# A decoder layer on one core: a new order of all steps, bulk loads behind the first stacks, two queues for them, and a third split tile

## The diff under test

1. ORDER is written anew for the whole kernel, with the same steps (cut below to the parts where each attention begins). The first scores now come before the last two projections of attention 1.
2. ScalarE's queue issued, in this order, rope and biases, the weights and bias of v, the second half of xT, the mask rows, the token ids, wo and a, X and bo. Now: rope and biases, mask rows, the weights and bias of v, half of the stacking DMAs of the first three projections (terms 1, 3, 5), with the second half of xT after the first of them, and wo and a when the third has landed. X, bo and the token ids are issued by SP's queue behind the maxima of the second batch.
3. GpSimd adds bo to X before it makes the expert masks, not after.
4. In attention 1 the split parts rotate over three tiles; the third lies over yT, so the first YT waits for the last stack. Projections of attention 1 wait for the one three back.
5. The first two gates (SILU) of the experts and the first two of the FFN wait until the values of the last batch of the attention before them have been weighed.

```diff
@@ -106,49 +106,46 @@
 
 
 ORDER = """
-    # attention 1: projections, and the maxima of the first batches
-    PROJ 0 0 k 0; PROJ 0 0 q 0; PROJ 0 0 q 1; V 0 0; PROJ 0 1 k 0; PROJ 0 1 q 0; V 0 1; S 0 0 0; S 0 0 1;
-    S 0 0 2; S 0 0 3; MAXT 0 0; S 0 1 0; S 0 1 1; PROJ 0 1 q 1;
-    # attention 1: the loop over groups
...
-    PROJ 1 0 q 0; HID moe 1 3; MULT moe 1 3; DOWN moe 1 2; PROJ 1 0 k 1; PROJ 1 0 q 1; DOWN moe 1 3;
-    RSTD ln2 1; V 1 0; S 1 0 0; S 1 0 1; NORM ln2 1; S 1 0 2; S 1 0 3; TR xn 1; S 1 1 0; MAXT 1 0; S 1 1 1;
-    RESIDUAL 0; PROJ 1 1 k 0; PROJ 1 1 q 0;
...
+    # attention 1
+    PROJ 0 0 k 0; PROJ 0 0 q 0; V 0 0; PROJ 0 0 q 1; PROJ 0 1 k 0; S 0 0 0; S 0 0 1; S 0 0 2; S 0 0 3; V 0 1;
+    MAXT 0 0; S 0 1 0; S 0 1 1; PROJ 0 1 q 0; PROJ 0 1 q 1; ST 0 0 0; ST 0 0 1; S 0 1 2; S 0 1 3; ST 0 0 2;
+    PV 0 0 0; MAXT 0 1; S 0 2 0; EVAC 0 0 0; PV 0 0 1; S 0 2 1; PV 0 0 2; S 0 2 2; S 0 2 3; TURN 0 0 0;
+    ST 0 0 3; MAXT 0 2; ST 0 1 0; PV 0 0 3; EVAC 0 0 1; S 0 3 0; ST 0 1 1; TURN 0 0 1; ST 0 1 2; PV 0 1 0;
...
+    # attention 2 begins
+    PROJ 1 0 k 0; RESIDUAL 0; WOA; PROJ 1 0 q 0; RSTD ln2 1; DOWN moe 1 3; PROJ 1 0 k 1; NORM ln2 1; V 1 0;
+    PROJ 1 0 q 1; TR xn 1; S 1 0 0; PROJ 1 1 k 0; S 1 0 1; PROJ 1 1 q 0; S 1 0 2; S 1 0 3; S 1 1 0; MAXT 1 0;
+    S 1 1 1; PROJ 1 1 k 1; S 1 1 2; PROJ 1 1 q 1;
...
@@ -184,14 +181,34 @@
 NTH, RING_AT, TAIL = count_steps()
 
 
+ATTN1_PROJ = sum(s[:2] == ("PROJ", 0) for s in PLAN)
+
+
 def step_at(kind, n):
 
     return [s for s in PLAN if s[0] == kind][n - 1]
 
 
+def split_before(step):
+
+    n = NTH[step]
+    back = 3 if step[1] == 0 else 2 if n > ATTN1_PROJ + 2 else 3
+    return step_at("PROJ", n - back) if n > back else None
+
+
 def rows_of(step):
 
     return KV_HEADS * HD if step[1] == 0 and step[3] == "k" else P
+
+
+SPQ, ACTQ = 0, 1
+
+
+def terms_of(step, queue):
+
+    if step[1] == 0 and step[2] == 0:
+        return range(queue, TERMS, 2)
+    return range(TERMS) if queue == SPQ else range(0)
 
 
 def step_count(kind, a):
@@ -292,6 +309,7 @@
 
 
         w_raw = over("ctx_sb", 0, "w_raw", [P, FT, WIDE], F32)
+        late_parts = over("yT", 0, "late_parts", [P, PARTS, HALF], BF16)
         b_raw = over("masks", 0, "b_raw", [COPIES * RANK, FF], F32)
         w_l = over("ctx_sb", 0, "w_l", [P, FT, WIDE])
         w_early, w_late = over("xmT", 0, "w_early", [P, EARLY, WIDE]), over("ks", 0, "w_late", [P, FT - EARLY, WIDE])
@@ -327,6 +345,13 @@
         out_stored = sem("out_stored")
         pool_chain, dve_chain = sem("pool_chain"), sem("dve_chain")
 
+        def parts_at(step):
+
+            n = NTH[step]
+            if n <= ATTN1_PROJ:
+                return late_parts if n % 3 == 0 else parts[:, n % 3 - 1]
+            return parts[:, (n - 1) % 2]
+
         def slot_of(step):
             return slots[RING_AT[step][0]]
 
@@ -394,9 +419,9 @@
                     filled(sp, ("ST", 0, BATCHES - 1, GROUPS - 1))
                 heads = rows_of(step) // HD
                 of, dst = (Q_PARTS, qs) if w == "q" else (K_PARTS, ks)
-                for term in range(TERMS):
+                for term in terms_of(step, SPQ):
                     sp.dma_start(dst[term:STACK:TERMS, u, P // HD * m:P // HD * m + heads, :],
-                                 parts[0:rows_of(step), n % 2, of[term], :]) \
+                                 parts_at(step)[0:rows_of(step), of[term], :]) \
                         .then_inc(stacked[step], DMA_DONE)
 
             def stack_maxima(step):
@@ -420,6 +445,10 @@
                         sp.dma_start(dst[:], src).then_inc(in_attn2, DMA_DONE)
                 if step[0] == "MAXT":
                     stack_maxima(step)
+                if step == ("MAXT", 0, 1):
+                    sp.dma_start(X[:], x_tok).then_inc(in_x, DMA_DONE)
+                    sp.dma_start(bo1_sb[:], bo1.partition_broadcast(P)).then_inc(in_x, DMA_DONE)
+                    sp.dma_start(ids[:], token_ids.partition_broadcast(P)).then_inc(in_ids, DMA_DONE)
                 if step[0] == "ST" and step[1] == 1 and 6 <= GROUPS * step[2] + step[3] < 6 + FT:
 
                     f = GROUPS * step[2] + step[3] - 6
@@ -474,11 +503,11 @@
             for step in PLAN:
                 kind = step[0]
                 if step == ("V", 0, 1):
-                    expert_masks()
                     pool.wait_ge(in_x, 2 * DMA_DONE)
                     for t in range(TILES):
                         ins = pool.tensor_tensor(X[:, t, :], X[:, t, :], bo1_sb[:], ALU.add)
                     ins.then_inc(bias_added, 1)
+                    expert_masks()
                 if kind == "RSTD":
                     tiles = norm_tiles(*step[1:])
                     s = slice(tiles[0], tiles[-1] + 1)
@@ -517,9 +546,6 @@
             act.dma_start(rope[:], rope_in).then_inc(in_rope, DMA_DONE)
             act.dma_start(bk1_sb[:], bk1).then_inc(in_rope, DMA_DONE)
             act.dma_start(bq1_sb[:], bq1).then_inc(in_rope, DMA_DONE)
-            act.dma_start(wv1_sb[:], wv1).then_inc(in_v1, DMA_DONE)
-            act.dma_start(bv1_sb[:], bv1.partition_broadcast(P)).then_inc(in_v1, DMA_DONE)
-            act.dma_start(xT[:, :, HALF:TOKENS], x_feat[:, :, HALF:TOKENS]).then_inc(in_x2, DMA_DONE)
             words = "p u h (c n) -> p (u h c) n"
             rows, per_seq = slice(STACK, MAX_ROW), [HALVES * HEADS * HALF // SEQ, SEQ // 2]
             act.dma_start(qs[rows].bitcast(F32).rearrange(words, n=SEQ // 2),
@@ -528,12 +554,24 @@
             act.dma_start(ks[STACK:MAX_ROW + PARTS].bitcast(F32).rearrange(words, n=SEQ // 2),
                           mask_rows[MASK_ROWS:].unsqueeze(1).broadcast_to([MASK_ROWS + PARTS, *per_seq])) \
                 .then_inc(in_masks, DMA_DONE)
-            act.dma_start(ids[:], token_ids.partition_broadcast(P)) \
-                .then_inc(in_ids, DMA_DONE)
+            act.dma_start(wv1_sb[:], wv1).then_inc(in_v1, DMA_DONE)
+            act.dma_start(bv1_sb[:], bv1.partition_broadcast(P)).then_inc(in_v1, DMA_DONE)
+
+            for step in (("PROJ", 0, 0, "k", 0), ("PROJ", 0, 0, "q", 0), ("PROJ", 0, 0, "q", 1)):
+                _, _, u, w, m = step
+                act.wait_ge(split_done, NTH[step])
+                heads = rows_of(step) // HD
+                of, dst = (Q_PARTS, qs) if w == "q" else (K_PARTS, ks)
+                for term in terms_of(step, ACTQ):
+                    act.dma_start(dst[term:STACK:TERMS, u, P // HD * m:P // HD * m + heads, :],
+                                  parts_at(step)[0:rows_of(step), of[term], :]) \
+                        .then_inc(stacked[step], DMA_DONE)
+                if w == "k":
+                    act.dma_start(xT[:, :, HALF:TOKENS], x_feat[:, :, HALF:TOKENS]).then_inc(in_x2, DMA_DONE)
+
+            act.wait_ge(stacked["PROJ", 0, 0, "q", 1], TERMS * DMA_DONE)
             for dst, src in ((wo1_sb, wo1), (wo2_sb, wo2), (a_sb, a_in)):
                 act.dma_start(dst[:], src).then_inc(in_attn, DMA_DONE)
-            act.dma_start(X[:], x_tok).then_inc(in_x, DMA_DONE)
-            act.dma_start(bo1_sb[:], bo1.partition_broadcast(P)).then_inc(in_x, DMA_DONE)
 
             for step in PLAN:
                 kind = step[0]
@@ -550,8 +588,8 @@
 
                     n = NTH[step]
                     filled(act, step)
-                    act.wait_ge(stacked[step_at("PROJ", n - 2)], TERMS * DMA_DONE)
-                    act.activation(parts[:, n % 2, 0, :], slot_of(step)[:, 0:HALF],
+                    act.wait_ge(stacked[split_before(step)], TERMS * DMA_DONE)
+                    act.activation(parts_at(step)[:, 0, :], slot_of(step)[:, 0:HALF],
                                    ACT.Copy).then_inc(one_ready, 1)
                 if kind == "V" and step[1] == 1:
                     u = step[2]
@@ -570,6 +608,8 @@
                 if kind == "YT":
                     n = NTH[step]
                     filled(act, step)
+                    if n == 1:
+                        act.wait_ge(stacked["PROJ", 0, 1, "q", 1], TERMS * DMA_DONE)
                     if n > 2:
 
                         a, b = divmod(n - 3, BATCHES)
@@ -612,6 +652,8 @@
                     filled(act, step)
                     if n > 2:
                         act.wait_ge(hidden_ready, n - 2)
+                    if step[2] == 0 and step[3] < 2:
+                        act.wait_ge(pv_done, NTH["PV", int(step[1] == "ffn"), BATCHES - 1, GROUPS - 1])
                     act.activation(silu[:, n % 2, 0:width], slot_of(step)[:, 0:width], ACT.Silu) \
                         .then_inc(silu_ready, 1)
                 if kind == "MOD":
@@ -628,7 +670,7 @@
                 _, a, u, w, m = step
                 n = NTH[step]
                 rows = rows_of(step)
-                src, rest, part = slot_of(step)[0:rows, 0:HALF], full[0:rows, n % 2, :], parts[0:rows, n % 2]
+                src, rest, part = slot_of(step)[0:rows, 0:HALF], full[0:rows, n % 2, :], parts_at(step)[0:rows]
                 filled(dve, step)
```

(60 more changed lines are left out.)

## The computation

```python
def attn1(x):                     # 16 query heads of 16, 4 key/value heads, causal
    q, k, v = x @ Wq.T + bq, x @ Wk.T + bk, x @ Wv.T + bv
    q, k = rope(q), rope(k)       # one factor (cos + sin) for each token and place in a head
    att = softmax(where(causal, q @ k.T / sqrt(16), -inf))
    return (att @ v) @ Wo.T + bo

def experts(x, ids, C):           # Wg = Wu = Wd = C, (4, 256, 256)
    out = 0
    for e in range(4):
        y = (silu(x @ C[e].T) * (x @ C[e].T)) @ C[e].T
        out = where(expert_of(ids) == e, y, out)
    return out

def ffn(x):
    attn = attention(rmsnorm(x, ln1_w), Wq, Wk, Wv, Wo)    # 16 heads, causal
    h = rmsnorm(x, ln2_w)
    gate = silu(h @ W_in.T + 0.1 * tanh(attn @ A) * (h @ A) @ B)
    return x + (gate * (h @ W_up.T)) @ W_down.T

x = layernorm(x + attn1(x))
x = layernorm(x + experts(x, ids, C))
x = layernorm(x + ffn(x))
```

## Where the time went without the edit

| | before |
|---|---|
| median of 3 runs | 375.46 us (372.15 to 381.43) |
| the profiled execution | 377.8 us, its span 376.0 us |
| TensorE busy | 312.2 us, 83% of the span |
| VectorE busy | 228.8 us, 61% |
| ScalarE busy | 106.7 us, 28% |
| GpSimd busy | 76.1 us, 20% |
| chain that ended last | PE 55%, DVE 17%, issue 8%, DMA 8%, SP's queue 5% |
| the first matmul of scores | at 47.5 us |

### Its profile

One profiled execution on the slowest core, in us unless ns is written; L12 is line 12 of the kernel. 1 busy time (PEld: TensorE's weight loads), 2 busy tenths in 40 slices (PEclk: granted clock), 3 DMA queues, 4 the chain that ended last, 5 costly groups with the idle time before them and its releaser, 6 DMA issues.

```text
span 376.0 us, 6000 instructions
## 1 busy us (share of the span) xinstructions
PE 312.2 (83%) x2408; PEld 217.0 (58%) x2408; DVE 228.8 (61%) x401; ACT 106.7 (28%) x152; POOL 76.1 (20%) x77
## 2 busy tenths in 40 slices
PE   1920779899879859979995886999999999999991
PEld 0400454546435549878773543667766777778771
DVE  0706987767742468696679855575454755475335
ACT  0100002263646521312211142355487323111110
POOL 5049950000000053446106600000000000010001
PEclk9975657999998999989998588799999999999997
DMA  6992430360000000000253037204150000001001
GB/s 186 109 240 49 116 95 4 87 199 4 0 5 0 2 0 2 1 3 0 73 159 105 3 83 192 66 5 128 65 172 2 2 0 0 2 11 47 1 0 56
DMA packets 18516, 21.35 MB, mean 57 GB/s; under 512 B 4169, under 2 KB 15113, under 8 KB 18233
## 3 DMA queue, kind: packets, MB, share of 16 engines
q1 hardware_dynamic: 16112, 17.51, 16.4%
q10 hardware_dynamic: 2377, 3.46, 5.0%
HBM read 9.49 MB, written 1.05 MB: 28 GB/s over the span
## 4 chain that ended last, share of the span: by engine, by line
PE 55%; DVE 17%; issue 8%; DMA 8%; SPq 5%; POOL 3%; ACT 2%; POOLq 0%; DVEq 0%; ACTq 0%
PE slot L861 14%; PE attn_out L997 6%; PE slot L970 6%; PE slot L935 5%; PE slot L947 5%; SPq L398 4%; DMA ks<-parts 3%; DVE neg_max L696 3%; PE attn_out L861 3%; PE slot L896 3%; PE turned_ps L861 3%; PE turned_ps L1013 2%; DVE full L652 2%; POOL probs L511 2%; DMA xT<-x_feat 2%
## 5 line engine op out<-in xcount | busy, mean ns | idle before, releaser
L546 ACT ACTIVATE probs<-slot 128x1024 f32<-128x1024 f32 x64 | 47.9, 811 | 78.8 <-PE slot L947 78.7
L486 POOL TENSOR_TENSOR rstd<-shifted,minus_half 128x2 f32<-128x2 f32 (+1 forms) x10 | 7.8, 784 | 250.1 <-DVE shifted L670 250.1
L696 DVE TENSOR_REDUCE neg_max<-slot 128x4 f32<-128x1024 f32 x32 | 39.0, 1220 | 12.9 <-PE slot L947 12.3
L615 ACT ACTIVATE probs<-slot 128x512 f32<-128x512 f32 (+1 forms) x24 | 17.8, 740 | 89.5 <-PE slot L861 89.5
L935 PE MATMUL slot<-ks,qs 99*128 99x128 bf16 x384 | 32.4, 244 | 10.1 <-DVE full L652 3.2
L935 PEld LDWEIGHTS slot<-ks,qs 99*128 99x128 bf16 x384 | 26.9, 110 | 16.6 <-issue 4.2
L970 PE MATMUL slot<-qs,ks 102*128 102x128 bf16 (+1 forms) x240 | 27.9, 258 | 3.9 <-DMA qs<-max_parts 1.9
L812 DVE TENSOR_TENSOR probs<-probs,slot 128x512 f32<-128x512 f32 x16 | 11.0, 686 | 29.2 <-PE turned_ps L861 15.4
L997 PE MATMUL attn_out<-probs,v 128*32 128x128 f32 (+1 forms) x512 | 28.6, 355 | 0.0
L511 POOL TENSOR_TENSOR probs<-probs,masks 128x512 f32<-128x512 f32 x16 | 20.2, 1286 | 26.9 <-ACT probs L615 26.9
L861 PE MATMUL slot<-xh_h,w_l 128*128 128x512 f32 x64 | 25.3, 395 | 0.0
(11 more groups left out here) (152 smaller groups left out, 670.7 us busy)
## 6 DMA issues: line engine op xcount, KB each, us to landing
qs<-parts SPq DMA_DIRECT2D x48, 128.0 KB, 2.4
ks<-parts SPq DMA_DIRECT2D x24, 128.0 KB, 2.4
w_raw<-w_ffn SPq DMA_DIRECT2D x8, 384.0 KB, 4.8
X<-x_tok ACTq DMA_DIRECT2D x1, 1024.0 KB, 13.5
ctx_sb<-ctx_t SPq DMA_DIRECT2D x1, 1024.0 KB, 5.1
out<-X SPq DMA_DIRECT2D x4, 256.0 KB, 2.5
ks<-parts SPq DMA_DIRECT2D x12, 64.0 KB, 5.6
qs<-max_parts SPq DMA_DIRECT2D x48, 4.0 KB, 1.7
```

The source lines that it names most:

```text
L546: release(act.activation(probs[:, (n - 1) % BUFFERS, banks], slot_of(step)[:, banks], ACT.Exp, scale=SM_SCALE), step)
L615: act.activation(silu[:, n % 2, 0:width], slot_of(step)[:, 0:width], ACT.Silu) \
L696: ins = dve.tensor_reduce(neg_max[:, n % 2, HEADS + h:HEADS + h + GROUP], src[:, 0:2 * HALF].rearrange("p (c h k) -> p h c k", c=2, h=GROU ...
```

## On the chip

The edit saved 4.1% of the run time.

| | before | after |
|---|---|---|
| median | 378.08 us (372.15 to 381.43, 4 runs) | 358.87 us (356.85 to 359.37, 4 runs) |
| profiled execution, its span | 377.8, 376.0 us | 358.8, 357.0 us |
| TensorE busy | 312.2 us, 83% | 311.2 us, 87% |

The ratio is 0.959, with an interval of 0.950 to 0.969: faster by 4.1%. It compares fast executions alone, so it is smaller than the distance of the medians, as two of the four executions before, at 380.71 and 381.43 us, belong to a slower state. TensorE's busy time fell by only 1.0 us; nearly all that went is idle time.

A forecast was written before the change was run, and what follows sets the result against it. The prediction held the kernel bound by TensorE except in its first 47 us, where waits run through the first K projection. It summed 16.5 - 4 - 1 + 6 = 17.5 us gained, giving 358 us, range 346 to 368.

The forecast's parts named there:

- 17.5 us: Whole kernel: total predicted saving, summed as 16.5 - 4 - 1 + 6.
- The start: Before the first scores: bulk loads moved away, K stacked near 21 us, first scores near 31, 16.5 us gained.
- the 47.5: Attention 1 before the change: first score matmuls said to run at 47.48 us, read from the chain of waits.
- three more projections on VectorE: Before the first scores: three further projections at 3 to 4 us of VectorE each, putting first scores near 31 us.
- What goes back: Attention 1: one projection now stands behind the first scores and returns about 4 us.
- the forecast's 12.5: Start of attention 1: 16.5 us gained at the first scores, less about 4 us for one projection moved behind them.
- the GpSimd work and loads that return later: Later, where VectorE is loaded too: the masks' GpSimd work and X load cost about 1 us.
- The list: Between 180 and 232 us and in the loops: interleaving steps may take back some 6 us of TensorE's idle time.
- The third tile: Start of attention 1: a third split tile for VectorE, counted within the 16.5 us, with no size of its own.
- GpSimd beside VectorE: Start: a VectorE subtraction takes 2.49 us beside GpSimd's mask work, and a quick 0.69 us in the new start.
- The other side: First loops: moved loads and masks delay them, some 2 us wait in most of eight batches, ending at 378 us.

## Review

### Why the total was right and its parts were not

The main cause of the gain is the new list of steps. Alone it took the kernel from 375.3 to 366.4 us (ratio 0.978), and it is the condition under which the rest pays: all the other edits together, with the old list, gave 372.5 us (0.991), behind the new list they gave the way from 366.4 to 358.9. Of that last step the late bulk loads carry 4.9 us, since with them alone put back the kernel took 363.8, and the third split tile none beside them, since without it the kernel took 357.0. What the 2.6 us between 366.4 and 363.8 come from stays open: two queues, the tile while the loads are early, the order on ScalarE's queue and on GpSimd, and the wait of the first gates all lie in that step, and it is hardly clear of the noise.

**The forecast of 358 us (346 to 368) held; the median was 358.9.** That it came so close is in part luck: its 17.5 us were counted from 375.5, the ratio of 0.959 makes some 15, and the terms of the sum did not come true one by one.

**The start.** The forecast said that the first stack of K lands 10 us sooner once the bulk loads are away, and that the first scores come 16.5 us sooner, at 31 instead of 47.5. The early landing came: the six copies of 64 KB landed 2.1 to 2.4 us after their issue, the last of them near 19 us instead of at 31.4, and with late loads alone VectorE's wait for the stack ended at 24.9. But the 47.5 was misread. The chain of waits leaves out what it doesn't run through; TensorE's timeline has the first scores at 43.9. The scores began at 25.6, so the gain is 18.3 us, and its size was close because both ends were off. The other end was off in one term: three more projections on VectorE, 3 to 4 us each, were said to stand between the stack and the scores. Between the stack and the scores VectorE had in fact only the values of V and the first step of one projection to do, and TensorE ran from 17.1 to 25.6 us without a pause. Nor does the gain belong to the loads alone, as the forecast had it: the new list by itself brought the first scores to 33.2 us, all the other edits without it to 30.1.

**What goes back.** One projection, 4 us, was said to stand behind the first scores. It is more, 5.4 us, as the stretch from the first scores to the first turned ones grew from 18.35 to 23.77. The net of 12.9 us at that point is near the forecast's 12.5.

**The step that failed: adding up the parts as if each stood alone.** The forecast took 12.5 us for the start, whatever the list, 6 us for the list, and 1 us for the GpSimd work and loads that return later. With the old list and all other edits the start was 14.9 us earlier at the first turned scores, and the median only 2.8 us lower. The loop of attention 1 took 76.6 instead of 66.9 us. Two waits stand behind that, one hidden by the other, and both came from the new place of the loads, with GpSimd adding the bias before the masks, and not from the start:

- The experts' context now stood behind X, bias and ids on SP's queue and landed 10 us after its issue, while the old list has ScalarE split it early in the loop, ahead of an exponent. TensorE waited 6.8 us for that exponent. With the context issued first, this wait went and the time stayed: 372.3 us after 372.5.
- In the kernel with the context first, the late ids had moved 21.5 us of GpSimd's masks (75.8 to 97.3 us) in front of the first normalisation, for whose power VectorE then waited 13.9 us and TensorE 14.0 for VectorE. With the masks made early again, the loop fell from 78.7 to 66.1 us, and the profiled span to 360.6; the timed runs scattered from 362.4 to 372.3, so the saving in the time isn't settled.

The new list has the first split of the context and the first normalisation much later. GpSimd's timeline of the changed kernel has the last mask and the first power of the normalisation, with the idle time before it:

```profile
94.03 2.77 POOL L500 TENSOR_SCALAR masks<-xn 128x1024 bf16<-128x1024 int32 x1
99.11 0.73 POOL L515 TENSOR_TENSOR rstd<-shifted,minus_half 128x2 f32<-128x2 f32 x1 [2.31 <-DVE shifted L712]
```

The masks were done 2.3 us before the power was asked for. The loop of attention 1 was only some 2.5 us longer than with the new list alone (60.7 against 58.2), part of that at a granted clock of 0.97 instead of 1.00. The forecast's 1 us for this compares with 2.5 us behind the new list and 9.6 us behind the old.

**The list.** It was given 6 us, from idle time between 180 and 232 us and in the loops. Alone it measured 8.9, and its trace puts the largest part in the loop of attention 1, 66.9 to 58.2 us, 1.1 of it moved work, and with a granted clock of 1.00 instead of 0.97, whose part was not separated. Attention 2 and the FFN together gained 2.7 us, the experts lost 1.7. The list also makes the start shorter, by 3.5 us at the first turned scores, which the forecast did not count to it. With the new list in attention 1 alone the trace had the same gain up to the experts, but the median was 372.1 us with an interval that reaches no change, as the experts then took 71.1 instead of 65.3 us. So where the list's gain lies is read from traces, and not shown by that run.

**The third tile.** The forecast counted it among what frees VectorE. It is so in the old kernel, where with the tile alone the time was 368.5 us (ratio 0.982). In the changed kernel with two tiles, where the stack lands early and the list puts V between the projections, VectorE asked for its tile at 24 us and found it free. The tile and the removal of the bulk loads cure the same wait, so their gains at the start don't add up.

**GpSimd beside VectorE.** The forecast ascribed a subtraction's 2.49 instead of 0.69 us to the mask work on GpSimd. In the changed kernel, where GpSimd stands idle from 7.4 to 69.7 us, the same subtraction took 0.69 to 0.70 us throughout the start. In the kernel before, GpSimd's and VectorE's timelines show which of the mask work it was:

```profile
32.06 2.16 POOL L470 TENSOR_TENSOR masks<-masks 128x1024 bf16<-128x1024 bf16 x1
34.31 3.09 POOL L467 TENSOR_SCALAR masks<-xn 128x1024 bf16<-128x1024 int32 x1
```

```profile
32.29 2.48 DVE L652 TENSOR_TENSOR full<-full,parts 128x512 f32<-128x512 f32 x1
35.98 0.69 DVE L659 TENSOR_TENSOR parts<-full,parts 128x512 bf16<-128x512 f32 x1
```

The Trainium skill (SBUF — State Buffer, "SBUF: two separate sides") says that VectorE and GpSimd share a pair of ports that one instruction holds alone while the other engine's is blocked. The trace agrees in one half: the subtraction of 2.48 us began inside GpSimd's product of masks and ended 0.55 us after it. In the other half it doesn't: the subtraction at 35.98 us ran wholly inside a comparison of 3.09 us and took its usual 0.69. The ports themselves are in no row. The forecast's quick 0.69 us for the new start came true.

**The other side.** The strongest case against, moved loads and a poor order that eat the start's gain and end at 378, is what the old list showed in kind: 374.6 us with the late loads alone, no faster than its kernel before (ratio 1.002). It didn't come about as the new list reads what the late loads bring later: behind it they gained 4.9 us.

### What to carry to other kernels

When a load is moved later, follow it to its first reader in program order on every engine, and then to what stands behind that reader: here a 0.7 us power behind 21 us of masks made TensorE wait 14 us, and a context load behind X made it wait 7. Two edits that cure the same wait don't add up, and an edit that cures one wait can make another, as the late loads did with the old list, so measure each alone and in company before its gain is told. The chain of waits is not a list of events: take the first use of a tile from the engine's timeline.

### What the runs showed of the hardware

- Two waits in one loop hid each other: with TensorE's 6.8 us of the one taken away, the other grew to 14.0 us in its place, and the time moved from 372.5 to 372.3 us.
- Bulk loads on one engine's queue delay small copies on another's: before the change, 64 KB stacks issued by SP landed in up to 13.2 us while ScalarE's bulk loads ran; with only X, its bias and the ids moved away (and GpSimd's order with them), the longest took 6.8 us. The Trainium skill (DMA: Bandwidth & Descriptors, "Issuing engines are not separate DMA queues") says that DMAs run on the same 16 DMA engines whichever engine starts them. The traces agree in this.
- A bias of 32 KB, issued behind 288 KB of mask rows, took 9.1 us from issue to landing (6.1 us in the kernel before, where it stood ahead of them), and held the first V product, and with it TensorE, for 3.0 us. It is a cost of the new start that is still there:

```profile
17.12 3.65 PE L953 MATMUL slot<-wv_sb,xT 128*128 128x64 f32 x16 [2.97 <-DMA bv_sb<-bv]
```
